# The store and the load of a 512-element vector move from the sync queue to ScalarE's queue

### Which function is being tuned?

```python
h0 = relu(layernorm(x))
h = h0 @ W_sa
scores = (h @ a_sa[0, :256])[:, None] + (h @ a_sa[0, 256:])[None, :]
e = where(adj != 0, exp(-leaky_relu(scores, 0.01)), 0)
x_a = (e / (sum(e, axis=1) + 1e-5)) @ h
x_b = adj @ (h0 @ W_gcnb) + b_gcnb
attn_a = sigmoid(concat([adj @ h0, h0]) @ Wa.T + ba)   # attn_b likewise with Wb, bb
out = x + sigmoid(attn_a * x_a + attn_b * x_b)
```

### Which lines change?

The two functions move from the sync engine's program to ScalarE's. There the store stands behind `to_cfac`, which moves from pair 8 to pair 9 of the group before, and the load stands in pair 12. The semaphores and the transfers themselves are the same.

```diff
@@ block.sync
-            def store_l(g):
-                sp.wait_ge(own_done, own_dots(g) + 3 * GB)
-                with nc.allow_non_contiguous_dma(reason="a column of l a block"):
-                    sp.dma_start(l_dram[g, :, :].rearrange("b p -> p b"), lcol[:, g * GB:(g + 1) * GB]).then_inc(l_stored, 16)
-
-            def load_l(g):
-                sp.wait_ge(l_stored, 16 * g)
-                if g >= 2:
-                    sp.wait_ge(exp_done, (g - 1) * NB)
-                sp.dma_start(lbc[:, g % 2, :], l_dram[g:g + 1, :, :].rearrange("g b p -> g (b p)").to_broadcast((P, GW))).then_inc(l_in, 16)
-
...
-                    if p == PG * (g - 1) + 13:
-                        store_l(g)
-                    if p == PG * (g - 1) + 15:
-                        load_l(g)
@@ block.scalar
+            def store_l(g):
+                act.wait_ge(own_done, own_dots(g) + 3 * GB)
+                with nc.allow_non_contiguous_dma(reason="a column of l a block"):
+                    act.dma_start(l_dram[g, :, :].rearrange("b p -> p b"), lcol[:, g * GB:(g + 1) * GB]).then_inc(l_stored, 16)
+
+            def load_l(g):
+                act.wait_ge(l_stored, 16 * g)
+                if g >= 2:
+                    act.wait_ge(exp_done, (g - 1) * NB)
+                act.dma_start(lbc[:, g % 2, :], l_dram[g:g + 1, :, :].rearrange("g b p -> g (b p)").to_broadcast((P, GW))).then_inc(l_in, 16)
...
-                if g + 1 < NG and jp == 8:
+                if g + 1 < NG and jp == 9:
                     to_cfac(g + 1)
+                    store_l(g + 1)
+                if g + 1 < NG and jp == 12:
+                    load_l(g + 1)
```

### Where does the old version spend its time?

How to read it: one execution, slowest core, us unless ns; L and a number is a source line. 1 busy time by engine, 2 the same in 40 slices (tenths; PEclk the granted TensorE clock), 3 DMA queues, 4 the chain that set the end, 5 groups by cost and what they waited for, 6 DMA issues and landing times.

```text
span 705.4 us, 9118 instructions
## 1 busy us (share of the span) xinstructions
PE 656.3 (93%) x3018; PEld 538.7 (76%) x3018; DVE 591.7 (84%) x966; ACT 374.7 (53%) x548; POOL 448.1 (64%) x209
## 2 busy tenths in 40 slices
PE   3686789999999999999999999999999999999996
PEld 2465568887788878887788878887788877888875
DVE  5999997799769997699877997699967996788955
ACT  4775655455445564464355654455554544556541
POOL 4686767556675586565764666665865657747851
PEclk9899899999999999999999999999999999999999
DMA  8966398546995259854896439855899419966200
GB/s 310 363 243 223 41 330 300 208 150 43 362 326 209 90 160 343 315 212 15 299 325 242 150 95 344 317 189 88 209 315 321 182 12 309 330 224 225 81 0 31
DMA packets 55183, 150.44 MB, mean 213 GB/s; under 512 B 8672, under 2 KB 21088, under 8 KB 55136
## 3 DMA queue, kind: packets, MB, share of 16 engines
q1 hardware_dynamic: 54416, 148.67, 64.1%
q10 hardware_dynamic: 720, 1.19, 0.6%
HBM read 78.52 MB, written 4.21 MB: 117 GB/s over the span
## 4 chain that ended last, share of the span: by engine, by line
PE 64%; DVE 17%; DMA 13%; issue 5%; ACT 1%; DVEq 0%; SPq 0%; ACTq 0%
DMA mask<-raw 12%; PE conv_ps L681 12%; PE conv_ps L682 11%; PE attn_ps L695 11%; PE attn_ps L697 11%; PE attn_ps L696 11%; DVE junk L477 7%; PE post_ps L706 6%; DVE g_all L508 4%; DVE g_lo L513 3%; DVE stats L464 1%; PE post_ps L732 1%; DMA raw<-in_adjt 1%; DVE x_lo L483 1%; DVE stage L572 0%
## 5 line engine op out<-in xcount | busy, mean ns | idle before, releaser
L307 POOL TENSOR_TENSOR esum<-esum,g_all 128x1024 f32<-128x1024 f32 x120 | 393.7, 3281 | 216.9 <-DVE g_all L508 210.3
L359 ACT ACTIVATE e_ps<-lbc,nr 128x512 f32<-128x512 f32 x256 | 170.0, 688 | 147.7 <-DVE g_all L508 146.1
L695 PE MATMUL attn_ps<-g_hi,x_hi 128*128 128x512 f32 x512 | 203.5, 397 | 27.3 <-DVE g_lo L513 27.3
L681 PE MATMUL conv_ps<-mask,x_hi 128*128 128x512 f32 x512 | 203.1, 397 | 8.4 <-DMA mask<-raw 8.2
L682 PE MATMUL conv_ps<-mask,x_lo 128*128 128x512 f32 x512 | 201.8, 394 | 0.0
L697 PE MATMUL attn_ps<-g_lo,x_hi 128*128 128x512 f32 x512 | 200.8, 392 | 0.0
L696 PE MATMUL attn_ps<-g_hi,x_lo 128*128 128x512 f32 x512 | 200.8, 392 | 0.0
L513 DVE TENSOR_TENSOR g_lo<-g_all,g_hi 128x1024 fp32r<-128x1024 f32 x128 | 195.4, 1526 | 1.0 <-ACT g_hi L366 0.5
L508 DVE SCALAR_TENSOR_TENSOR g_all<-e_ps,cap,mask 128x512 f32<-128x512 f32 x256 | 179.3, 741 | 0.1
L695 PEld LDWEIGHTS attn_ps<-g_hi,x_hi 128*128 128x128 f32 x512 | 97.0, 189 | 53.6 <-DVE g_lo L513 36.0
L366 ACT ACTIVATE g_hi<-g_all 128x1024 fp32r<-128x1024 f32 x128 | 134.0, 1047 | 4.4 <-PE attn_ps L697 3.9
(11 more groups left out here) (72 smaller groups left out, 496.8 us busy)
## 6 DMA issues: line engine op xcount, KB each, us to landing
raw<-in_adjt SPq DMA_DIRECT2D x128, 512.0 KB, 5.2
mask<-raw SPq DMA_DIRECT2D x128, 512.0 KB, 4.4
xin<-in_x SPq DMA_DIRECT2D x16, 256.0 KB, 4.8
xin<-in_x SPq DMA_DIRECT2D x8, 512.0 KB, 5.7
out<-xin SPq DMA_DIRECT2D x7, 512.0 KB, 5.8
lbc<-l_scratch SPq DMA_DIRECT2D x7, 256.0 KB, 5.7
wraw<-in_weights ACTq DMA_DIRECT2D x1, 514.0 KB, 8.1
out<-xin SPq DMA_DIRECT2D x4, 128.0 KB, 1.8
```

What stands on the lines that cost most here:

```text
L307: pool.tensor_tensor(s, s, src, ALU.add).then_inc(esum_done, 1)
L359: act.activation(e_ps[:, n % 2, :], lbc[:, g % 2, :], ACT.Exp, bias=nr[:, j:j + 1], scale=-(1.0 - SLOPE)).then_inc(exp_done, 1)
L681: pe.matmul(conv_ps[:, f, :], x_hi[:, j, cols], m, start=(j == 0), stop=False)
L695: pe.matmul(attn_ps[:, f, :], x_hi[:, j, cols], hi, start=(j == 0), stop=False)
```

### What were the times without the change?

| | before |
|---|---|
| median of 3 runs | 714.22 us (711.37 to 714.49) |
| profiled execution, its own time | 707.58 us |
| its span | 705.4 us |
| TensorE busy (PE) | 656.3 us, 93% |
| VectorE busy (DVE) | 591.7 us, 84% |
| ScalarE busy (ACT) | 374.7 us, 53% |
| PE busy from 210 to 292 us | 80.37 us of 82.00 |
| ScalarE's idle time in the first group before `cap` (L416), a pair | 1.31 us |
| VectorE's pair that frees the mask buffer of the move at 246.69 us, its end | 240.9 us |
| mask move, median from issue to landing | 4.4 us |
| store of `l` (L231), issue / landing | 0.39 us / 9.0 to 11.0 us, median 9.2 |
| load of `lbc` (L237), issue / landing | 0.54 us / median 5.7 us |
| sync queue's waits before the store of `l` (L231) | 82.9 us in 7, up to 12.1 |

### What was expected?

TensorE was taken to bound the kernel where the change acts; removing its 2.6 us of mask waits, taken as -2.8 us for weight loads, with almost no ScalarE cost, gave 711.4 us, range 708.5 to 715.0.

### Faster or slower?

The kernel now needs 1.2% less time.

The changed kernel takes 704.14 us (median of four, 703.59 to 704.44) against 712.8 us for the kernel before in the same comparison (711.35 to 714.49): ratio 0.9877, 95% interval 0.9847 to 0.9907. It is faster by 8.7 us, and outside the range of the prediction.

The account below looks back on a forecast made before the run.

Parts of the forecast that it names:

- Bounds and stop: 210 to 292 us: TensorE busy 80.37 of 82 us; the store of l holds the sync queue from 233.02 to 245.65.
- The price of a late mask: TensorE, 60 to 700 us: only five listed mask waits, 2.6 us in all, lie on its path and are gained.
- for weight loads: TensorE: weight loads that wait as well raise the gain from 2.6 to 2.8 us.
- One execution for all: Whole kernel: mask waits listed between 60 and 700 us, taken as 2.8 us, set the gain behind the 711.4 us forecast.
- The waits for `g_lo`: TensorE, 60 to 700 us: 19.0 us of waits from VectorE's own work on the dots stay untouched.
- the cost on ScalarE: ScalarE: fourteen issues, 6.5 us in all, almost all hidden in idle time; at most 0.9 us may show in the first group.
- The feared stop at the load: ScalarE, seven groups: late store stops it 3 us each, half reaching TensorE, about 722 us; chance of slower 0.10.

### Why was the prediction wrong in its size and right in its mechanism?

**The cause.** The sync queue feeds TensorE with masks, with about 14 us of lead. In each of six groups of the kernel before it spent that lead by two parts that add up: it stopped in order until VectorE's dots were ready, which put the move of one mask 5.7 us late (246.69 us, against 240.98 with the store at a place where the queue doesn't stop), and that mask then went behind the 2 KB store in one queue and took 13.1 us to land instead of 3.8. That is 5.7 + 9.3 = 15.0 us late for a mask that lands at 244.8 otherwise and is needed at 259.06, or 0.7 us too much; the matmul on it began 0.78 us late. Over six groups that made 4.4 us, and the masks issued behind it lost 0.5 to 1.5 us more. Neither part alone costs anything. With only the wait put back into the changed kernel it took 702.87 us, and with the transfers kept on the sync queue but moved to where they don't stop it 703.73 us, against 709.25 for the kernel before on that chip. With the store one pair earlier, where the mask it holds is needed 5.1 us sooner, the kernel took 748.67 us. So the gain of the change is the lost lead of one mask a group, and ScalarE's queue is only one way to give it back.

**Bounds and stop: right.** The forecast said that TensorE bounds the kernel and that the store of `l` holds the sync queue for 12 us a group; after the change the queue's waits for the dots, 82.9 us, are gone, and the mask is issued at 241.94 and lands at 245.0, as forecast (240.9 and 245.5).

**The price of a late mask: wrong, and this is the first failed step, the smaller one.** The forecast took the 2.6 us of listed waits for masks as the whole of what lay on TensorE's path. The same trace holds 4.6 us of it. Matmuls begin every 0.227 us and last 0.39, so a listed wait begins only when the modelled end of the one ahead has passed, some 0.16 us after the next could have begun, and the matmul behind a gap follows after 0.33 instead of 0.23. A gap with 0.61 us of wait costs 0.89, and one group's delay of 0.39 us isn't listed at all. The forecast's 0.2 us "for weight loads" stood in for 2.0. With 4.6 us in place of 2.8 it would have said 709.6 us, still inside its range, so this step explains 1.8 of the 7.3 us by which it missed.

**One execution for all: wrong, the second step and the larger one.** The forecast subtracted the loss of an execution of 707.58 us from a median of 714.22. With the lead used up, what a mask lands later is paid in full: over eighteen groups of three traces of the kernel before TensorE's delay was the landing time (12.5 to 13.4 us) less 12.2 us, within 0.15. The masks behind it added 0.5 to 1.5 us a trace. So these traces of the kernel before took 4.9, 5.3 and 6.0 us more than the changed one (557.3 us) between the same two matmuls, and the one that the forecast used was the cheapest. The times agree: the kernel before had medians of 712.8, 709.25, 707.76 and 708.92 us in four comparisons, the changed one 704.14 and 703.72. From the profiled execution of 707.58 the forecast would have been 703.0 with the 4.6 us; the changed kernel's took 704.24, of which 1.6 us were lost in the first 24 us, ahead of anything that the change moves. That leaves some 5.5 us of the miss to the base: 704.14 and 4.6 make 708.7 us, near the later medians of the kernel before, where the forecast started from 714.22. Executions of 714 us weren't seen again (706.73 to 712.55 us later), and what made them slow isn't shown.

**What stays open.** The first comparison's gain of 8.7 us is more than the 4.9 to 6.0 us that any trace shows, and a later one gave 4.0 us (ratio 0.9938, 0.9922 to 0.9954). No trace exists of an execution of 711 to 714 us. Longer landings could explain them, and so might the last 10 us, where one execution of the kernel before lost 2.2 us at a granted clock of 0.51; one execution of the changed kernel lost 1.1 us there too. The direction is sure in every comparison; the medians differ by 4.0 to 8.7 us.

**The waits for `g_lo` and the cost on ScalarE: right.** TensorE waits 19.0 us for `g_lo` before and 19.1 after. ScalarE took the fourteen issues without loss: its waits before the exponentials are 146.1 us before and 146.7 after, and in the first group, where up to 0.9 us might have shown, TensorE's stream loses nothing from 24 to 113 us. The feared stop at the load of 3 us a group didn't come, but there was little to spare. In the third group the store was issued at 248.36 and landed 9.2 us later, at 257.6, and the load's turn came at 259.98. In the fourth and the seventh group the store took 11.7 and 12.0 us, and ScalarE issued the load the moment it had landed (340.95 and 583.73), 0.2 and 0.4 us late; its engine was still busy with exponentials issued before.

**The other queue.** The forecast blamed the place behind the store in one queue for the 13.1 us, and that is a third of it at most. With the store issued at its old moment from ScalarE's queue, the mask in the sync queue landed in 9.3 to 11.3 us: 1.3 to 3.4 us better than behind it, but far from the 3.1 to 5.5 us of the same mask with no store ahead of it. Of the third group's 9.3 us of delay (13.1 less 3.8) the other queue took away 3.4. The mask move issued 2.4 us after the store in the changed kernel, in the other queue, took 9.7 us as well. The Trainium skill, DMA: Bandwidth & Descriptors, section "Issuing engines are not separate DMA queues", has transfers of all issuing engines run on the same 16 DMA engines and interleave. The trace agrees that a second queue is no second path, as these 9.7 us show; but the 13.1 us of the mask in the store's own queue show that the order in a queue is worth something when one transfer consists of very short runs. A part of the 3.4 us, though, is that the store's packets began 2.7 us after its issue from ScalarE's queue and within 0.9 us from the sync queue, which let 0.42 MB pass ahead of them. In the same page's section "Queues, rings and completion order" each DMA engine takes turns between the queues it has work for; this fits the 1.5 us in which the store's packets moved, when the sync queue's data moved too (324 GB/s), against 1 GB/s with the store ahead in the same queue. What holds everything up for some microseconds behind the store's packets, in either queue, is not shown.

### What carries over to other kernels?

Work out the lead of a prefetch queue where it is shortest: add up the stop of the issuing queue and the longest landing of what stands ahead, and compare the sum with the distance to the use. In a queue that feeds the bounding engine, a wait for computed data and a store of many short runs ahead of the same prefetch add up; moving such a store two pairs later in the same queue gave the whole gain here, as did another queue. And price a gap in a pipelined engine by the distance between beginnings, against the distance in a full stretch, not by the listed wait, and from more than one execution when the lead is used up.

### What did the runs show of the hardware?

- A store of 512 runs of 4 bytes, 2 KB in all, took 8.7 to 11.5 us to land in the median of each trace, on either queue, longer than a load of 512 KB (4.8 to 5.2 us). From the sync queue its packets had moved 1.2 us after the issue, and it landed 8 us later; in between the transfers behind it in its queue moved at 0 to 118 GB/s, and in the third group the 410 to 430 GB/s came back 2.2 us after the landing.
- With the store issued at the same moment from the other queue, the mask move took 9.3 to 11.3 us instead of 12.5 to 13.4.
- With gaps of 5.1 us and more in its stream TensorE's granted clock was 0.50 (1.2 GHz) for 3 to 5 us behind the gap, with matmuls every 0.43 us instead of 0.227, which added 1.4 to 2.3 us to the gap. Through the gaps of at most 1.15 us at mask 13 it stayed at 1.00.
